# Local attention in a fused decoder layer: fp32 spreading of the probabilities, mask and bias placed otherwise

### What does this kernel compute?

```python
h = layernorm(x)
q, k, v = (proj(h, W, b) for W, b in ((Wq, bq), (Wk, bk), (Wv, bv)))   # 16 heads of 8
scores = q . k / sqrt(8)                       # (b, head, query, key)
scores = where(abs(key - query) <= 2, scores, -1e9)      # a window of 5 places
out = softmax(scores) @ v
x = x + out @ Wo.T + bo
```

### What was edited?

- The probabilities are copied once from PSUM as fp32, and the spread is one fp32 product per place where it was two fp32r products. The subtraction on VectorE, the semaphore for it and the rounding of the spread matrix on GpSimd are gone. In this kernel an fp32 product is two instructions in the trace, an fp32r or bf16 product one.
- The window mask was added to the scores after the fold, by one bf16 product of 320 columns. Now it is added ahead of the fold by three bf16 products of 512 columns into three bands of 32 rows. With nothing left to accumulate onto, the step from folded scores to tokens is four transposes where it was four fp32 products (eight instructions).
- The output bias was two fp32r products (a high and a low part). Now both parts are in one operand, at rows 0 and 32, and one product adds them.
- The four small shift instructions of a group on VectorE are one.

```diff
         def fold(g):
...
+            for at in range(0, WIN * AH, 2 * AH):
+                pe.matmul(ps_turn[at:min(at + 2 * AH, WIN * AH), :], mask16[:, at:min(at + 2 * AH, WIN * AH)],
+                          t["ident16"][:].unsqueeze(1).broadcast_to([P, GT, P]), start=True, stop=False,
+                          skip_group_check=True)
             for w in (0, 2, 4, 1, 3):
                 at = w // 2 * 2 * AH
-                mm = pe.matmul(ps_turn[at:at + 2 * AH, :], winfold[:, w, :], prod[:, w, :], start=(w % 2 == 0),
+                mm = pe.matmul(ps_turn[at:at + 2 * AH, :], winfold[:, w, :], prod[:, w, :], start=False,
                                stop=(w % 2 == 1 or w == WIN - 1), skip_group_check=True)
...
         def token_scores(g):
-            pe.matmul(scores, t["ident16"][:], mask16[:].unsqueeze(1).broadcast_to([P, GT, WIN * AH]), start=True,
-                      stop=False, skip_group_check=True)
             for j in range(GT):
-                mm = pe.matmul(ps_score[:, j * WIN * AH:(j + 1) * WIN * AH], scT[:, j * P:(j + 1) * P],
-                               c("ident")[0:WIN * AH, 0:WIN * AH], start=False, stop=True, skip_group_check=True)
+                mm = pe.transpose(ps_score[:, j * WIN * AH:(j + 1) * WIN * AH], scT[:, j * P:(j + 1) * P],
+                                  c("ident")[0:WIN * AH, 0:WIN * AH])
...
         def spread(g, n):
-            pe.wait_ge(s_plo, g + 1)
+            pe.wait_ge(s_probs, g + 1)
             wait(pe, s_pv, (WIN * g, WIN * g + 2, WIN * g + 3)[n])
-            for part, start in ((p_hi, True), (p_lo, False)):
-                for w in SPREAD[n]:
-                    rows = slice(w // 2 * 2 * AH, min(w // 2 * 2 * AH + 2 * AH, WIN * AH))
-                    mm = pe.matmul(ps_spread[:, w // 2 % 2, :], winspread_r[rows, w, :], part[rows, :], start=start,
-                                   stop=not start, skip_group_check=True)
+            for w in SPREAD[n]:
+                rows = slice(w // 2 * 2 * AH, min(w // 2 * 2 * AH + 2 * AH, WIN * AH))
+                mm = pe.matmul(ps_spread[:, w // 2 % 2, :], winspread[rows, w, :], probs[rows, :], start=True, stop=True,
+                               skip_group_check=True)
...
         def output(g):
-            for part in (bo_hi, bo_lo):
-                pe.matmul(ps_out, first_row[:], part[:].unsqueeze(1).broadcast_to([P, GT, D]), start=part is bo_hi,
-                          stop=False, skip_group_check=True)
+            pe.matmul(ps_out, two_rows[:], bo_parts[:].unsqueeze(1).broadcast_to([P, GT, D]), start=True, stop=False,
+                      skip_group_check=True)
...
         def shifts(g):
-            for j in range(GT):
-                dve.tensor_scalar(shift[:, j:j + 1], nm.meanvar[:, j, 0:1], nm.rstd[:, j:j + 1], -1.0, ALU.mult,
-                                  ALU.mult).then_inc(s_shift, 1)
+            dve.scalar_tensor_tensor(out=shift[:], in0=nm.meanvar[:, :, 0], scalar=-1.0, in1=nm.rstd[:, :],
+                                     op0=ALU.mult, op1=ALU.mult).then_inc(s_shift, 1)
...
-        def low_part(g):
-            dve.wait_ge(s_phi, g + 1)
-            dve.tensor_tensor(p_lo[:], ps_pT, p_hi[:].bitcast(F32), ALU.subtract).then_inc(s_plo, 1)
```

More of the change, by code:

```diff
@@ L158, in window @@
     kpad, vpad = sb("kpad", [P, GS, PADSEQ]), sb("vpad", [P, 4, GS, PADSEQ])
-    winspread, winspread_r = sb("winspread", [WIN * AH, WIN, P]), sb("winspread_r", [WIN * AH, WIN, P], F32R)
+    winspread = sb("winspread", [WIN * AH, WIN, P])
     winfold = sb("winfold", [P, WIN, 2 * AH])
@@ L172, in window @@
     sinv = sb("a_sinv", [P, GT, AH])
-    p_hi, p_lo = sb("a_p_hi", [WIN * AH, GN], F32R), sb("a_p_lo", [WIN * AH, GN], F32R)
+    probs = sb("a_probs", [WIN * AH, GN])
     pv = sb("a_pv", [P, WIN, GN])
@@ L177, in window @@
     mask16 = sb("a_mask16", [P, WIN * AH], BF16)
-    first_row = sb("a_first_row", [P, P], F32R)
-    bo_hi, bo_lo = sb("a_bo_hi", [P, D], F32R), sb("a_bo_lo", [P, D], F32R)
+    two_rows = sb("a_two_rows", [P, P], F32R)
+    bo_parts = sb("a_bo_parts", [P, D], F32R)
+    LOW = slice(32, 64)
     ps_turn, ps_qkv, ps_score, ps_spread = ps["T"], ps["Q"], ps["S"], ps["R"]
@@ L189, in window @@
     s_exp, s_sum, s_inv, s_pn = sem("a_exp_done"), sem("a_sum_done"), sem("a_inverse_done"), sem("a_probs_ready")
-    s_pturned, s_phi, s_plo = sem("a_probs_turned"), sem("a_p_hi_ready"), sem("a_p_lo_ready")
+    s_pturned, s_probs = sem("a_probs_turned"), sem("a_probs_copied")
     s_folded, s_scT = sem("a_scores_folded"), sem("a_scT_ready")
@@ L199, in window @@
                                                                            "winspread"))
-    s_pads, s_cast, s_made = sem("a_pads_zeroed"), sem("a_winspread_ready"), sem("a_mask_and_bias_parts_made")
+    s_pads, s_made = sem("a_pads_zeroed"), sem("a_mask_and_bias_parts_made")
     N = GROUPS
@@ L243, in fold @@
                 pe.wait_ge(s_fold_in, 16)
+                pe.wait_ge(s_made, 2)
+            for at in range(0, WIN * AH, 2 * AH):
+                pe.matmul(ps_turn[at:min(at + 2 * AH, WIN * AH), :], mask16[:, at:min(at + 2 * AH, WIN * AH)],
+                          t["ident16"][:].unsqueeze(1).broadcast_to([P, GT, P]), start=True, stop=False,
+                          skip_group_check=True)
             for w in (0, 2, 4, 1, 3):
                 at = w // 2 * 2 * AH
-                mm = pe.matmul(ps_turn[at:at + 2 * AH, :], winfold[:, w, :], prod[:, w, :], start=(w % 2 == 0),
+                mm = pe.matmul(ps_turn[at:at + 2 * AH, :], winfold[:, w, :], prod[:, w, :], start=False,
                                stop=(w % 2 == 1 or w == WIN - 1), skip_group_check=True)
@@ L252, in token_scores @@
             wait(pe, s_pn, g)
-            if g == 0:
-                pe.wait_ge(s_made, 2)
-            pe.matmul(scores, t["ident16"][:], mask16[:].unsqueeze(1).broadcast_to([P, GT, WIN * AH]), start=True,
-                      stop=False, skip_group_check=True)
             for j in range(GT):
-                mm = pe.matmul(ps_score[:, j * WIN * AH:(j + 1) * WIN * AH], scT[:, j * P:(j + 1) * P],
-                               c("ident")[0:WIN * AH, 0:WIN * AH], start=False, stop=True, skip_group_check=True)
+                mm = pe.transpose(ps_score[:, j * WIN * AH:(j + 1) * WIN * AH], scT[:, j * P:(j + 1) * P],
+                                  c("ident")[0:WIN * AH, 0:WIN * AH])
             mm.then_inc(s_sc, 1)
@@ L271, in spread @@
             if g == 0 and n == 0:
-                pe.wait_ge(s_cast, 1)
-            pe.wait_ge(s_plo, g + 1)
+                pe.wait_ge(s_spread_in, 16)
+            pe.wait_ge(s_probs, g + 1)
             wait(pe, s_pv, (WIN * g, WIN * g + 2, WIN * g + 3)[n])
-            for part, start in ((p_hi, True), (p_lo, False)):
-                for w in SPREAD[n]:
-                    rows = slice(w // 2 * 2 * AH, min(w // 2 * 2 * AH + 2 * AH, WIN * AH))
-                    mm = pe.matmul(ps_spread[:, w // 2 % 2, :], winspread_r[rows, w, :], part[rows, :], start=start,
-                                   stop=not start, skip_group_check=True)
+            for w in SPREAD[n]:
+                rows = slice(w // 2 * 2 * AH, min(w // 2 * 2 * AH + 2 * AH, WIN * AH))
+                mm = pe.matmul(ps_spread[:, w // 2 % 2, :], winspread[rows, w, :], probs[rows, :], start=True, stop=True,
+                               skip_group_check=True)
             mm.then_inc(s_spread, 1)
         def output(g):
-            pe.wait_ge(s_plo, min(g + 2, N))
+            pe.wait_ge(s_probs, min(g + 2, N))
             if g == 0:
@@ L358, in step @@
                 wait(act, s_spread, len(SPREAD) * g)
-                act.activation(p_hi[:], ps_pT, ACT.Copy).then_inc(s_phi, 1)
+                act.activation(probs[:], ps_pT, ACT.Copy).then_inc(s_probs, 1)
             if live(i, 0, N):
@@ L367, in step @@
             if live(i, 0, N):
-                act.wait_ge(s_shift, GT * (i + 1))
+                act.wait_ge(s_shift, i + 1)
                 wait(act, s_turned, i)
@@ L450, in step @@
                 weighted(i - 4, 4)
-            if live(i, 3, N):
-                low_part(i - 3)
             if live(i, 0, N):
@@ L507, in step @@
                 pool.tensor_copy(mask16[:], c("winmask")).then_inc(s_made, 1)
-                pool.tensor_copy(first_row[:], c("ident")[:, 0:1].broadcast_to([P, P])).then_inc(s_made, 1)
+                first, low = (c("ident")[:, r:r + 1].broadcast_to([P, P]) for r in (0, LOW.start))
+                pool.tensor_tensor(two_rows[:], first, low, ALU.add).then_inc(s_made, 1)
                 pool.wait_ge(s_small, 16)
-                pool.tensor_copy(bo_hi[:], t["bo"]).then_inc(s_made, 1)
+                pool.tensor_copy(bo_parts[:], t["bo"]).then_inc(s_made, 1)
                 pool.wait_ge(s_made, 4)
-                pool.tensor_tensor(bo_lo[:], t["bo"], bo_hi[:].bitcast(F32), ALU.subtract).then_inc(s_made, 1)
-                pool.wait_ge(s_spread_in, 16)
```

(4 more changed lines are left out.)

### What did one profiled run look like?

How to read it: one execution, slowest core, us unless ns; L and a number is a source line. 1 busy time by engine, 2 the same in 40 slices (tenths; PEclk the granted TensorE clock), 3 DMA queues, 4 the chain that set the end, 5 groups by cost and what they waited for, 6 DMA issues and landing times.

```text
span 800.2 us, 23868 instructions
## 1 busy us (share of the span) xinstructions
PE 731.8 (91%) x8896; PEld 558.3 (70%) x8896; DVE 666.2 (83%) x1480; ACT 505.4 (63%) x1196; POOL 550.1 (69%) x587
## 2 busy tenths in 40 slices
PE   4899878887789999999997999899999999979996
PEld 1355457666467878888876788677888888757885
DVE  3798758997698999999994897899999999967894
ACT  4655236887467777777774443677777777754432
POOL 3588754433587888888882464698888888864450
PEclk9999865555899999999997999999999999996999
DMA  9200001221000000000000000000000000000101
GB/s 307 52 1 1 0 1 41 55 41 60 1 1 3 2 2 2 3 2 3 2 3 1 1 1 2 1 3 2 3 2 4 2 3 2 2 2 1 41 27 40
DMA packets 27841, 14.53 MB, mean 18 GB/s; under 512 B 17792, under 2 KB 25088, under 8 KB 27728
## 3 DMA queue, kind: packets, MB, share of 16 engines
q1 hardware_dynamic: 27056, 12.25, 5.7%
q10 hardware_dynamic: 672, 0.75, 0.3%
HBM read 10.90 MB, written 2.10 MB: 16 GB/s over the span
## 4 chain that ended last, share of the span: by engine, by line
POOL 33%; PE 31%; issue 23%; DVE 7%; ACT 4%; POOLq 1%; DMA 0%; DVEq 0%; ACTq 0%
POOL c_rot L1322 12%; POOL c_rsum L1332 11%; POOL c_pnorm L1313 8%; PE ps L1425 5%; PE ps L236 3%; PE ps L1400 3%; PE ps L1402 3%; PE ps L1401 3%; PE ps L278 2%; PE ps L633 2%; POOL c_ssc L1307 2%; PE ps L246 2%; PE ps L657 1%; PE ps L292 1%; PE ps L1434 1%
## 5 line engine op out<-in xcount | busy, mean ns | idle before, releaser
L1332 POOL TENSOR_TENSOR c_rsum<-c_rcos,c_rsin 128x512 f32<-128x512 f32 x128 | 161.2, 1280 | 15.5 <-DVE c_rsin L1238 15.5
L1322 POOL TENSOR_TENSOR c_rot<-c_rsum,c_inv 128x512 f32<-128x512 f32 x128 | 130.8, 1043 | 11.3 <-ACT c_inv L1192 7.8
L1237 DVE TENSOR_TENSOR c_rcos<-ps,c_costab 128x512 f32<-128x512 f32 x128 | 87.7, 685 | 30.0 <-ACT c_sq L1167 29.9
L1313 POOL TENSOR_TENSOR c_pnorm<-c_prob,c_sinv 128x512 f32<-128x512 f32 x64 | 66.7, 1043 | 38.8 <-DVE c_sinv L1277 38.8
L1167 ACT ACTIVATE c_sq<-ps 128x512 f32<-128x512 f32 x128 | 75.5, 590 | 26.3 <-PE ps L1060 24.2
L1058 PE MATMUL ps<-wqkv_hi,c_x_hi 128*128 128x512 f32 x192 | 87.9, 458 | 2.5 <-ACT b_decay L764 1.4
L1238 DVE TENSOR_TENSOR c_rsin<-ps,c_sintab 128x512 f32<-128x512 f32 x128 | 86.9, 679 | 0.0
L1173 ACT ACTIVATE c_qkT<-ps 128x512 f32<-128x512 f32 x128 | 76.2, 595 | 3.2 <-PE ps L1144 3.1
L1269 DVE TENSOR_REDUCE c_ss<-c_sq 128x16 f32<-128x1024 f32 x64 | 77.2, 1207 | 0.0
L1059 PE MATMUL ps<-wqkv_lo,c_x_hi 128*128 128x512 f32 x192 | 76.7, 400 | 0.0
L1084 PEld LDWEIGHTS ps<-lwo,c_oT 128*128 128x128 f32 x512 | 69.6, 200 | 9.7 <-ACT c_oT L1222 4.8
(11 more groups left out here) (189 smaller groups left out, 1872.7 us busy)
## 6 DMA issues: line engine op xcount, KB each, us to landing
b_ctxT<-in_ctxT SPq DMA_DIRECT2D x8, 256.0 KB, 3.5
ctxpad<-in_ctx SPq DMA_DIRECT2D x32, 64.0 KB, 3.0
out<-Y SPq DMA_DIRECT2D x8, 256.0 KB, 2.2
wqkv<-in_wqkv SPq DMA_DIRECT2D x2, 768.0 KB, 7.3
w<-in_w SPq DMA_DIRECT2D x2, 341.0 KB, 5.1
X<-in_x SPq DMA_DIRECT2D x2, 256.0 KB, 4.4
X<-in_x SPq DMA_DIRECT2D x1, 512.0 KB, 7.3
lwo<-in_lwo SPq DMA_DIRECT2D x2, 256.0 KB, 5.3
```

The costliest lines, as they stand in the source:

```text
L1237: dve.tensor_tensor(rcos[:, heads], qk[:, heads], costab[:, heads], ALU.mult).then_inc(s_rcos, 1)
L1313: pool.tensor_tensor(pnorm[:], prob[:, g % 2], sinv[:].unsqueeze(2).broadcast_to([P, LH, SEQ]), ALU.mult).then_inc(s_pn, 1)
L1322: pool.tensor_tensor(rot[:, heads], rsum[:, heads], inv[:, heads].unsqueeze(2).broadcast_to([P, LH, LHD]), ALU.mult).then_inc(s_rot, 1)
L1332: pool.tensor_tensor(rsum[:, heads], rcos[:, heads], rsin[:, heads], ALU.add).then_inc(s_rsum, 1)
```

### How fast was the old version?

| what | value |
|---|---|
| time, median of 3 runs | 804.71 us (801.75 to 806.59) |
| the profiled execution | 801.98 us, span 800.2 us |
| busy over the span: TensorE (PE), VectorE (DVE), ScalarE (ACT), GpSimd (POOL) | 91%, 83%, 63%, 69% |
| busy in 35 to 55 us: PE, DVE, ACT, POOL | 19.98, 18.09, 12.07, 16.85 us of 20 |
| granted TensorE clock, 0 to 75 us | 1.00 |
| granted clock, 75 to 95 / 95 to 115 us | 0.92 / 0.59 |
| granted clock, 135 to 195 us | 0.50 |
| one step of local attention, from spread (1, 3) at 64.88 us to the next at 75.16 us | 10.28 us |
| the key projection in that step (L236, two instructions) | 0.86 us |

### Did it help?

Slower: a run takes 1.1% more time than it did.

The changed kernel takes 813.44 us (median of 7 runs, 810.15 to 816.49); the kernel before 806.25 us (7 runs, 801.75 to 807.62). The medians are 7.2 us apart; the ratio on record is 1.0113 with a 95% interval of 1.0091 to 1.0136, which is about 9 us slower. The profiled execution of after took 814.52 us with a span of 812.5 us, against 801.98 and 800.2 us before.

The account below looks back on a forecast made before the run. Local attention from about 34 to 83 us was taken as bound by TensorE. About -0.3 us a step, -1.7 over six, with drain and first steps made -3 to -3.5 of 804.7: 801.5 us, range 797 to 807.

Parts of the forecast that it names:

- The step that failed: Spread batches in a full-clock step of local attention: each 0.66 us batch becomes 0.86, +0.2 three times, +0.6 us.
- The query projection: Behind batch (1, 3): 1.13 us against the key projection's 0.86, waiting for input; the longer batch hides about 0.2.
- The other terms of a step: Full-clock step, besides spread and query projection: transposes -0.42 us, one bias product fewer -0.33, mask +0.08.
- The step from folded scores to tokens: Transposes in a full-clock step: they take half of 0.85 us, so -0.42 us.
- The mask: Window mask in a full-clock step: grows from 0.14 us to one round of 512 columns, about 0.22, so +0.08.
- The bias: Output bias in a full-clock step: one product of two goes, -0.33 us.
- The drain: Lower-clock end: batches +0.3 to +0.4 us and biases -0.57 nearly cancel; VectorE's 0.70 low part goes; with transposes -1.5.
- The first steps: First three steps of local attention, where the chain alternates between ScalarE and TensorE: a few tenths of a us saved.
- My way to the slower side: A batch's two fp32 products do not overlap, a pair takes 1.7 us; kernel near 817 us; slower overall 0.10.

### Why was the prediction wrong?

I predicted 801.5 us, 3 us faster, with a range of 797 to 807 us; the measured 813.44 us is outside and on the other side.

**The main cause is the fp32 spread of the probabilities.** With the spread alone changed in the old kernel, the time was 816.04 us against 803.37 us (ratio 1.0149); with the spread alone put back in the new one, 800.51 us against 803.37 us (ratio 0.998). By these ratios the spread costs 1.3 to 1.5%, 11 to 12 us, against about 9 us for the whole change; the other parts seem to give a little back, which the intervals do not resolve. In the traces a batch of spreads, one or two of the five places of a group, went from 0.66 to between 1.05 and 1.13 us at full clock and from 1.22 to 2.08 us at the lower one.

**The step that failed: "I expect a batch to become 0.86 us: +0.2 three times, +0.6."** It became 1.05 to 1.13 us, +1.26 us a step. I took the 0.66 us of the old batch as it stood, and the new batch as two bare passes of 0.43 us. The two figures were not of one kind: the old held its fixed cost and the new did not. Consecutive fp32r products of 512 columns elsewhere in the trace of before show the bare work (timeline of TensorE; read the starts, not the modelled durations):

```profile
301.16 0.39 PE L1060 MATMUL ps<-wqkv_hi,c_x_lo 128*128 128x512 f32 x1
301.39 0.39 PE L1058 MATMUL ps<-wqkv_hi,c_x_hi 128*128 128x512 f32 x1
301.62 0.40 PE L1059 MATMUL ps<-wqkv_lo,c_x_hi 128*128 128x512 f32 x1
```

They start 0.23 us apart at full clock, while the fp32 key projection of 512 columns takes 0.86 us, nearly four times that. Two fp32r products were thus about 0.46 us of work and 0.2 us of fixed cost; one fp32 product is 0.86 us of work and the same 0.2 us (an estimate from these rows). Replacing two fp32r products by one fp32 product nearly doubles the work, though the instruction count is the same. The Trainium skill ("FP8 and Floating Point Precision", TensorE Precision Notes) says that true fp32 takes four passes through the array; this trace agrees, with 0.86 us against 0.23 us.

**The query projection was to hide 0.2 us; it gave 0.07** (1.13 to 1.06 us), and a wait of 0.03 us ahead of it went. I held its excess over the key projection, 0.86 us, to be its wait for the input. After the change the input came in time and the 0.2 us stayed. Why it stays was not tried there. One run showed an excess of this kind at another place: with the batch of 16 rows ahead of the probabilities' transposes taken over 80 rows, those fell from 0.57 to 0.44 us, because their weights could be loaded early. The Trainium skill ("TensorEngine Tiling (Array Packing)", Key Properties) says that changing the tiling mode drains TensorE; the 0.13 us saved where one such change was avoided agree.

**The other terms of a step** came out well in sum and not singly. The step from folded scores to tokens was to give 0.42 us, half of 0.85, and gave 0.57 (four transposes in 0.28 us, 0.07 each, where each of the eight old instructions took 0.11). The mask was to add 0.08 us and added 0.06 (0.32 us ahead of a fold that became 0.12 us shorter, where the old mask took 0.14). The bias was to give 0.33 us and gave 0.23, since the product that stays keeps the 0.2 us of fixed cost; and about 0.2 us of that went into a wait for VectorE, which still read the PSUM that the next batch overwrites, and into that batch. With the spread put back the step was 9.63 us, 0.65 us under the old one; these terms without the spread and the query projection said 0.67. That is close by luck, as errors of both signs cancel.

**The drain, the last steps of local attention at the lower clock, was to bring -1.5 us and cost 2.7 us in the profile.** The low part of 0.70 us did leave the chain, but each batch cost 0.86 us more at the lower clock where I had allowed 0.3 to 0.4. This is the same mis-sized term once more.

**The first steps were to save a few tenths; they lost about 5 us in the profile.** The granted clock fell to 1.2 GHz twice before 43 us. Ahead of the transposes of h of step 2 TensorE stood idle longer, since its own work in the step ahead had become shorter and it waited for ScalarE all the same (timeline of TensorE, before and then after):

```profile
23.91 0.66 PE L228 MATMUL ps<-const,a_h 128*128 128x128 f32 x4 [0.50 <-ACT a_h L371]
```

```profile
24.10 0.66 PE L229 MATMUL ps<-const,a_h 128*128 128x128 f32 x4 [1.21 <-ACT a_h L371]
```

Filling such gaps with products that nobody reads kept the clock full (1.00 from 15 to 55 us, where it was 0.91 and 0.83) and brought the work at 50 us forward by 4.75 us. The four profiles of kernels with the shortened scores and no filling all had at least one early fall (as low as 0.50, 0.62, 0.58 and 0.63 as means over 4 us of the trace); the two with the old scores and no filling had none, nor had the two filled kernels. So the early falls are real and come with the shortened scores. Their share of the 9 us is not resolved. With the filling the ratio went from 1.0113 to 1.0076, 3 us less with intervals that overlap; but the kernel with the last batch over 80 rows, without filling, also came to 1.0076, though its profile had early falls and its step was only 0.12 us shorter. What lets the clock fall stays open too. One idle stretch does not decide it: with the spread put back the same 1.21 us of idle time stood at 24 us and the clock stayed full up to 33 us, and with the spread alone changed 1.30 us stood ahead of 34.84 us without a fall. Whether it is the shorter work, or that products became transposes, was not told apart. The Trainium skill ("TensorE: Matmul & The Clock Gate", Part 1) says that the array's clock follows how busy it has recently been; the filled kernel, with 18.38 us busy of 20 where it was 16.39, agrees.

**My way to the slower side was not what happened.** I feared that the two fp32 products of a batch would run one after the other. They overlap fully: four instructions for two places take 1.06 us, two for one place 1.05 us.

### What carries over to other kernels?

Before trading two fp32r products for one fp32 product, count passes over the columns, not instructions: here the fp32 product was nearly twice the work (0.86 against 0.46 us), and it was on the engine that set the pace, while at full clock the subtraction it saved was on one with slack. Split each measured duration into streaming and fixed cost before you scale it, and take both sides of a comparison from rows with the same fixed cost in them. Before you count a saving, look how close the next wait is: 0.23 us less for the bias met a wait 0.1 us away. Where a stage waits on another engine anyway, shortening TensorE's work there may lower its clock for the work that follows; here the early falls came with the shortened scores, and their cause was not isolated.

### What was not expected of the hardware?

- The fixed cost of a short product depends on its neighbour: transposes behind a spread of 16 rows took 0.57 us and behind one of 80 rows 0.44 us, with the same operands.
- The clock differs between executions of one kernel. The kernel with the last batch over 80 rows took 804.51 us in one execution, with one early fall, the clock full from 29 to 97 us and back at full level from 113 to 121 us; in five others, on another chip, it took 809.93 to 813.30 us. A single profile is no measure of a change of 1% here.
